# A new order for the opening of a fused attention kernel on one core

### Which function is being tuned?

```python
xn = layernorm(x)
q, k, v = xn @ Wq, xn @ Wk, xn @ Wv            # (2048, 1024), heads of 64
logits = q @ k.T / 8 + causal                  # for each head
x = x + concat(softmax(logits) @ v) @ Wo + bo
x_int = clip(round(layernorm(x) / scale), -127, 127)
x = x + (x_int * scale) @ (ternary_weight - 1).T + bias
```

### What does the change do?

The list `BEFORE` is written anew: mostly one other piece stands between every two items, unit 0 comes after the third k and q, and the values get entries of their own. The statistics of blocks 1 to 3 are taken ahead of the low part of the first turn. The first k and q, the second k and two later q go to named banks. The ternary weight is turned early, in a bank of `st_1`. The first split of the weights moves from VectorE to GpSimd, behind the constant rows. The spare copies of k and q for GpSimd get a part of `yT` each instead of sharing `recip`, and `yT` is cleared after the last of them. The rows of a shift go in two transfers instead of eight, in all pairs.

```diff
...
 BEFORE = [
-    ("ln", 0), ("turn", 0), ("k", 0), ("ln", 1), ("end", "k", 0), ("q", 0), ("turn", 1), ("v", 0),
-    ("end", "q", 0), ("items", 0, 8), ("shift", 0), ("v", 1), ("turn", 2), ("k", 1), ("end", "k", 1),
-    ("turn", 3), ("q", 1), ("end", "q", 1), ("unit", 0), ("k", 2), ("items", 8, 14), ("q", 2),
-    ("items", 14, 16), ("end", "k", 2), ("unit", 1), ("end", "q", 2), ("items", 16, 20), ("unit", 2), ("v", 2),
-    ("items", 20, 26), ("unit", 3), ("shift", 1), ("v", 3), ("items", 26, 32), ("k", 3), ("end", "k", 3),
-    ("q", 3), ("unit", 4), ("end", "q", 3), ("items", 32, 34), ("v", 4), ("items", 34, 40), ("v", 5),
-    ("items", 40, 44), ("unit", 5), ("v", 6), ("items", 44, 48), ("v", 7), ("items", 48, 52), ("sum", 0),
-    ("items", 52, 56), ("end", "sum", 0), ("unit", 6), ("items", 56, 57), ("unit", 7), ("items", 57, 59),
-    ("items", 59, 60),
+    ("ln", 0), ("stats", 1), ("turn", 0), ("roots", 1), ("k", 0), ("q", 0), ("norm", 1), ("end", "k", 0),
+    ("turn", 1), ("v", 0), ("end", "q", 0), ("k", 1), ("tw", 0), ("items", 0, 4), ("q", 1), ("items", 4, 8),
+    ("end", "k", 1), ("turn", 2), ("v", 1), ("shift", 0), ("end", "q", 1), ("turn", 3), ("k", 2), ("items", 8, 10),
+    ("q", 2), ("items", 10, 12), ("end", "k", 2), ("items", 12, 14), ("unit", 0), ("end", "q", 2),
+    ("items", 14, 16), ("v", 2), ("items", 16, 18), ("unit", 1), ("values", 0), ("items", 18, 20), ("v", 3),
+    ("items", 20, 22), ("unit", 2), ("values", 1), ("items", 22, 24), ("k", 3), ("items", 24, 26), ("shift", 1),
+    ("unit", 3), ("values", 2), ("end", "k", 3), ("items", 26, 28), ("q", 3), ("items", 28, 30), ("end", "q", 3),
+    ("items", 30, 32), ("values", 3), ("items", 32, 34), ("v", 4), ("items", 34, 36), ("unit", 4),
+    ("items", 36, 38), ("v", 5), ("items", 38, 40), ("unit", 5), ("values", 4), ("items", 40, 42), ("v", 6),
+    ("items", 42, 44), ("v", 7), ("items", 44, 46), ("unit", 6), ("values", 5), ("items", 46, 48), ("sum", 0),
+    ("items", 48, 54), ("end", "sum", 0), ("unit", 7), ("items", 54, 60),
 ]
 EARLY_ITEMS = [k for e in BEFORE[:BEFORE.index(("unit", 0))] if e[0] == "items" for k in range(e[1], e[2])]
-BESIDE = [e for e in BEFORE[:BEFORE.index(("unit", 1))] if e[0] == "q"]
+FIRST_BANK = {("k", 0): "max_0", ("q", 0): "max_1", ("k", 1): "st_1b", ("q", 1): "o", ("q", 2): "o"}
+BESIDE = [e for e in BEFORE if FIRST_BANK.get(e) == "o"]
 POOL_HELPS = [e for e in BEFORE if e in [(kind, c) for kind in "kq" for c in range(2, BLOCKS)]]
...
         ACC_POOL = [PER_BLOCK * (b + 1) - 1 for b in range(BLOCKS)]
         ACC_POOL0 = [sum(ACC_POOL[:b]) for b in range(BLOCKS)]
         ACC_POOL_PAIR = sum(ACC_POOL)
-        QY_DMAS = 16 * (2 + 2 * PER_BLOCK)
+        QY_DMAS = 16 * 4
         def is_shared(pair, b):
...
         def before_prev(n):
-            beside = BEFORE[n] in BESIDE
             for e in reversed(BEFORE[:n]):
-                if e[0] in EVENT_KINDS and (e in BESIDE) == beside:
+                if e[0] in EVENT_KINDS and FIRST_BANK.get(e) == FIRST_BANK.get(BEFORE[n]):
                     return e[0], Pair(0), e[1]
         def bank(kind, pair, arg):
-            return o_ps if pair.is_first and (kind, arg) in BESIDE else misc
+            named = {"max_0": max_ps[0], "max_1": max_ps[1], "st_1b": st_ps[1][:, 1, :], "o": o_ps}
+            return named[FIRST_BANK[kind, arg]] if pair.is_first and (kind, arg) in FIRST_BANK else misc
+        def spare(e):
+            n = POOL_HELPS.index(e)
+            return yT[:, BLOCK * n:BLOCK * (n + 1)]
         def item_bank(pair, k):
...
                 sp.dma_start(ya[0:HEAD, :].bitcast(F32), qa[0:HEAD, at].bitcast(F32)).then_inc(qy_in[b % 2], 16)
                 sp.dma_start(yb[HEAD:P, :].bitcast(F32), qb[HEAD:P, at].bitcast(F32)).then_inc(qy_in[b % 2], 16)
                 wait(sp, drained["shift"], pair.count(BLOCKS, b + 1))
-                for r in range(PER_BLOCK):
-                    cols = slice(P * r, P * (r + 1))
-                    sp.dma_start(ya[HEAD:HEAD + 1, cols].bitcast(F32), rows[r:r + 1, :].bitcast(F32)
-                                 ).then_inc(qy_in[b % 2], 16)
-                    sp.dma_start(yb[0:1, cols].bitcast(F32), rows[PER_BLOCK + r:PER_BLOCK + r + 1, :].bitcast(F32)
-                                 ).then_inc(qy_in[b % 2], 16)
+                sp.dma_start(ya[HEAD:HEAD + 1, :].rearrange("p (r c) -> p r c", c=P).bitcast(F32),
+                             rows[0:PER_BLOCK, :].rearrange("r (o c) -> r o c", o=1).bitcast(F32)
+                             ).then_inc(qy_in[b % 2], 16)
+                sp.dma_start(yb[0:1, :].rearrange("p (r c) -> p r c", c=P).bitcast(F32),
+                             rows[PER_BLOCK:2 * PER_BLOCK, :].rearrange("r (o c) -> r o c", o=1).bitcast(F32)
+                             ).then_inc(qy_in[b % 2], 16)
             x_dram = x.rearrange("o (t p) d -> p (o t) d", p=P)
             for c in range(BLOCKS):
...
                 if e[0] == "turn":
                     c = e[1]
                     pe.wait_ge(xn_done, c + 1)
+                    if c == 2:
+                        pe.wait_ge(twt_done, 1)
+                    elif c == 3:
+                        pe.wait_ge(drained["k"], 2)
                     for r in range(PER_BLOCK):
...
                     pe.wait_ge(xlo_done, 2)
+                    pe.wait_ge(drained["k"], 1)
                     for k in range(e[1], e[2]):
...
                         pe.wait_ge(consts, 3)
+                        pe.wait_ge(max_taken, len(EARLY_ITEMS))
+                    elif e[1] == 1:
                         pe.wait_ge(xlo_done, BLOCKS)
-                        pe.wait_ge(max_taken, len(EARLY_ITEMS))
                     scores(Pair(0), e[1])
-                    if e[1] == 1:
+                elif e[0] == "values":
+                    if e[1] == 0:
                         event_gone(pe, BESIDE[-1][0], Pair(0), BESIDE[-1][1])
-                    if 0 < e[1] < FIRST - 1:
-                        values(Pair(0), e[1] - 1)
+                    values(Pair(0), e[1])
                 elif e[0] in EVENT_KINDS:
...
                     event(e[0], Pair(0), e[1], before_prev(n))
-                if e == ("turn", BLOCKS - 1):
+                elif e[0] == "tw":
                     pe.wait_ge(tw_done, 1)
-                    pe.wait_ge(max_taken, max([e[2] for e in BEFORE[:n] if e[0] == "items"]))
-                    pe.transpose(max_ps[0][:, 0:P], tw_f[:, :], ident[:, :]).then_inc(twt_turned, 1)
-                    pe.wait_ge(twt_done, 1)
+                    pe.transpose(st_ps[1][:, 0, 0:P], tw_f[:, :], ident[:, :]).then_inc(twt_turned, 1)
             pe.wait_ge(consts, 4)
             def step(pair, s):
...
             act.activation(warm[:, :], eps[:, :], ACT.Sqrt)
             for e in BEFORE:
                 if e[0] == "ln":
-                    take_root(slice(PER_BLOCK, TILES) if e[1] else slice(0, PER_BLOCK), e[1] + 1)
+                    take_root(slice(0, PER_BLOCK), 1)
+                elif e[0] == "roots":
+                    take_root(slice(PER_BLOCK, TILES), 2)
                 elif e[0] == "turn":
                     c = e[1]
                     act.wait_ge(xt_turned, c + 1)
...
                     event(e[0], Pair(0), e[1])
                     if e in POOL_HELPS:
-                        n = POOL_HELPS.index(e)
-                        if n:
-                            act.wait_ge(drained[POOL_HELPS[n - 1][0]], POOL_HELPS[n - 1][1] + 1)
-                        act.copy(recip[:, :], bank(e[0], Pair(0), e[1])[:, :]).then_inc(spare_full, 1)
-                if e == ("turn", 3):
+                        act.copy(spare(e), bank(e[0], Pair(0), e[1])[:, :]).then_inc(spare_full, 1)
+                elif e[0] == "tw":
                     act.wait_ge(twt_turned, 1)
-                    act.copy(twT[:, :], max_ps[0][:, 0:P]).then_inc(twt_done, 1)
+                    act.copy(twT[:, :], st_ps[1][:, 0, 0:P]).then_inc(twt_done, 1)
             def step(pair, s):
                 now, u = at_step(pair, s)
...
                 ins.then_inc(chain, 1)
                 dve.wait_ge(chain, steps[0])
-            def measure(ts):
+            def add_stats(ts):
                 for t in ts:
                     ins = dve.bn_stats(stats[:, t, :], x_sb[:, t, :])
                 link(ins)
+            def aggregate(ts):
                 for t in ts:
                     ins = dve.bn_aggr(mean_var[:, t, :], stats[:, t, :])
                 ins.then_inc(var_done, 1)
+            def measure(ts):
+                add_stats(ts)
+                aggregate(ts)
             def invert_roots(tiles, n):
...
                     measure(range(PER_BLOCK))
                     invert_roots(range(PER_BLOCK), 1)
                     normalise(dve, range(PER_BLOCK)).then_inc(xn_done, 1)
-                    split_weights(dve, Pair(0))
-                elif e[0] == "ln":
+                elif e[0] == "stats":
                     for c in range(1, BLOCKS):
```

(39 more changed lines are left out.)

### What does the profiler show before the change?

One profiled execution on the slowest core, in us unless ns is written; L12 is line 12 of the kernel. 1 busy time (PEld: TensorE's weight loads), 2 busy tenths in 40 slices (PEclk: granted clock), 3 DMA queues, 4 the chain that ended last, 5 costly groups with the idle time before them and its releaser, 6 DMA issues.

```text
span 942.9 us, 13023 instructions
## 1 busy us (share of the span) xinstructions
PE 865.0 (92%) x3929; PEld 508.9 (54%) x3929; DVE 753.2 (80%) x1771; ACT 413.1 (44%) x605; POOL 498.6 (53%) x474
## 2 busy tenths in 40 slices
PE   4778999999999999999999999999999999978873
PEld 2444555555656555556565555556565555545432
DVE  7546889869887889879887888889887988779484
ACT  2522454345544543445543453455444444435241
POOL 5533645665466545665367446664466436645350
PEclk9968999999999999999999999999999999999886
DMA  3110211101100111110000120111000120100000
GB/s 92 34 22 2 48 23 56 24 21 23 34 6 18 47 29 52 23 37 17 23 13 12 48 79 2 23 43 30 6 16 23 23 79 1 23 12 1 23 0 22
DMA packets 27908, 26.27 MB, mean 28 GB/s; under 512 B 11200, under 2 KB 19136, under 8 KB 27328
## 3 DMA queue, kind: packets, MB, share of 16 engines
q1 hardware_dynamic: 27840, 25.46, 10.9%
HBM read 3.28 MB, written 1.05 MB: 5 GB/s over the span
## 4 chain that ended last, share of the span: by engine, by line
PE 64%; DVE 17%; issue 8%; ACT 4%; POOL 3%; POOLq 0%; DVEq 0%; ACTq 0%
PE o_ps L623 18%; PE max L586 13%; PE st L602 10%; PE st L605 10%; DVE part_max L837 5%; PE misc L560 3%; POOL acc L1098 2%; PE misc L539 2%; ACT probs L727 2%; PE misc L520 1%; DVE acc L864 1%; DVE ky_1a L789 1%; PE misc L507 1%; DVE recip L812 1%; DVE misc L820 1%
## 5 line engine op out<-in xcount | busy, mean ns | idle before, releaser
L1098 POOL TENSOR_TENSOR acc<-acc,probs 128x512 f32<-128x512 f32 (+5 forms) x256 | 339.7, 1327 | 218.2 <-ACT probs L727 203.0
L727 ACT ACTIVATE probs<-st 128x1024 f32<-128x1024 f32 (+1 forms) x320 | 280.8, 896 | 388.7 <-PE st L605 387.1
L837 DVE TENSOR_REDUCE part_max<-max 128x1 f32<-128x512 f32 x384 | 254.4, 683 | 51.0 <-PE max L586 47.0
L623 PE MATMUL o_ps<-probs,v 128*64 128x512 f32 (+3 forms) x1280 | 274.6, 548 | 2.2 <-POOL probs L1073 1.0
L868 DVE TENSOR_TENSOR acc<-acc,probs 128x512 f32<-128x512 f32 (+1 forms) x192 | 154.6, 805 | 5.0 <-ACT probs L727 3.2
L623 PEld LDWEIGHTS o_ps<-probs,v 128*64 128x64 f32 x1280 | 77.8, 137 | 131.2 <-issue 92.6
L1094 POOL TENSOR_TENSOR acc<-probs 128x512 f32<-128x512 f32 (+2 forms) x32 | 54.0, 1687 | 114.7 <-ACT probs L727 114.7
L1073 POOL TENSOR_SCALAR_AFFINE_SELECT probs<-probs 128x256 f32<-128x256 f32 x128 | 61.0, 477 | 65.7 <-ACT probs L727 63.7
L842 DVE TENSOR_REDUCE part_max<-max 128x1 f32<-128x256 f32 (+1 forms) x188 | 76.6, 407 | 16.7 <-PE max L586 16.3
L843 DVE CUSTOM_DVE_ANT_0 junk<-max,mask_qk 128x128 f32<-128x128 f32 x252 | 70.5, 280 | 7.7 <-PE max L586 6.7
L602 PE MATMUL st<-qx_1a,kx_1a 128*128 128x512 f32 (+2 forms) x160 | 61.5, 385 | 2.4 <-issue 2.4
(11 more groups left out here) (161 smaller groups left out, 1369.1 us busy)
## 6 DMA issues: line engine op xcount, KB each, us to landing
v<-xn SPq DMA_DIRECT2D x4, 1024.0 KB, 5.2
kx_0a<-kx_0a SPq DMA_DIRECT2D x16, 128.0 KB, 2.2
kx_0b<-kx_0b SPq DMA_DIRECT2D x16, 128.0 KB, 2.3
kx_1a<-kx_1a SPq DMA_DIRECT2D x16, 128.0 KB, 2.2
kx_1b<-kx_1b SPq DMA_DIRECT2D x16, 128.0 KB, 2.3
x_sb<-in_L_attn_x SPq DMA_DIRECT2D x4, 256.0 KB, 4.5
qy_0a<-qx_0a SPq DMA_DIRECT2D x8, 128.0 KB, 2.2
qy_0b<-qx_0b SPq DMA_DIRECT2D x8, 128.0 KB, 2.3
```

What stands on the lines that cost most here:

```text
L623: mm = pe.matmul(o_ps[HEAD * h:HEAD * (h + 1), c0:BLOCK], v_sb[pair.parity][:, j, HEAD * h:HEAD * (h + 1)], probs[u % RING][:, h, c0:BLOCK ...
L727: act.activation(probs[u % RING][:, :, c0:BLOCK], st_ps[u % 2][:, :, c0:BLOCK], ACT.Exp, scale=SCALE).then_inc(probs_done, 1)
L837: dve.tensor_reduce(part_max[:, b, row, ch:ch + 1], logits[:, :], AX.X, ALU.max).then_inc(max_taken, 1)
L1098: pool.tensor_tensor(to[:, :, c0:BLOCK], to[:, :, c0:BLOCK], probs[u % RING][:, heads, c0:BLOCK], ALU.add).then_inc(acc_pool, 1)
```

### What were the times without the change?

| | before |
|---|---|
| median of 3 runs | 939.0 us (936.93 to 945.23) |
| profiled execution, its own time | 944.65 us |
| span of that execution in the trace | 942.9 us |
| PE busy | 865.0 us (92%) |
| DVE busy | 753.2 us (80%) |
| POOL busy | 498.6 us (53%) |
| ACT busy | 413.1 us (44%) |
| PE's part of the chain that ended last | 64% |
| DVE's part of the chain | 17% |

### Faster or slower?

The edit saved 1.6% of the run time.

| | before | changed |
|---|---|---|
| median | 940.16 us (936.93 to 945.23, 4 runs) | 926.18 us (924.15 to 926.83, 4 runs) |
| ratio | | 0.984, 95% interval 0.981 to 0.9871 |
| span of the profiled execution | 942.9 us | 922.4 us |
| scores of unit 9 (just behind the reordered part) start at | 95.85 us | 80.78 us |
| VectorE busy up to there | 57.15 us | 57.19 us |

What follows compares the result with a forecast made beforehand. It took TensorE's progress through the opening of about 100 us as what counts: 7.2 us of waits removed net, plus about 2 us of clock, less 1 us for reappearing waits, gave 8 us, 939.0 to 931 us, range 920 to 942.

Steps and rivals of the forecast that it cites:

- The term for row maxima: In the opening, TensorE's thirteen waits for a row maximum cost 6.4 us; another piece between two items hides perhaps half, 3.2.
- the dip: Granted clock of 0.50 to 0.65 from 50 to 70 us, priced at 4.4 and 2.7 us; a third, about 2, counted.
- Fewer shift transfers move nothing: Claim that fewer transfers for the rows of a shift move nothing that TensorE waits for; no gain counted.
- The wait behind the spare copy: In the opening, TensorE's waits of 2.0 and 0.9 us go with an own place per block; 1.5 us counted.
- The head: Opening up to the first unit: gains of 2.0 and 1.5 us, less 1.0 us before the first projection.
- the second block's input: TensorE's second wait for normalised input, 3.5 us, shortens because statistics are taken earlier; 2.0 us counted.
- the turned ternary weight: In the opening, TensorE's wait of 1.5 us for it goes, as that transpose sits earlier in the queue.
- later first projection: Weight split on GpSimd behind four memsets and low part behind the statistics: an estimated 1.0 us lost before it.
- The strongest way to the other side: Later first units and more early items backlog ScalarE and GpSimd, lower clock lasts twice as long: 946 us; slower chance 0.08.
- waits that reappear: Allowance of 1 us taken off the summed gain for waits of the opening that come back.

### Why was the prediction right in direction and range, and short in size?

It said 931 us, 920 to 942. Measured were 926.18 us and 14.0 us less, where it had 8. Its larger chance, 0.50, stood on a change within 1%, and 0.42 on the faster by over 1% that came.

**The main cause.** The work ahead of the steady loop consists of "items" (matmuls whose row maxima VectorE takes) and of other pieces: projections to k, q and v, and "units" of scores and values. The new later order, mostly one other piece behind every two items, brings 9.0 of the 14.0 us: with the old order put back from the first unit on, and all else as changed, the kernel took 935.2 us against 926.2. Most of that is not TensorE's clock. With matmuls whose results nobody reads added to hold the clock up (0.98 on average up to the end of the reordered part in both, where without them it was 0.85 in the old order and 0.94 in the new), the old order took 932.2 us and the new one 924.0, 8.2 apart without an overlap; taking for the old order the one execution that had a high clock without them, 930.6, it is 6.6. What the order removes is the two engines taking turns. In a run of items VectorE sets the pace and TensorE waits; in the pieces between runs TensorE sets it, and VectorE waited up to 7.0 us at a stretch, against 2.1 in the new order. VectorE's work up to unit 9, just behind the reordered part, is 57.2 us in both kernels, and the time around it fell from 95.9 to 80.8 us. Which of the moves inside the new order counts most was not tested.

The Trainium skill, "Perfetto Trace Analysis", section "Optimization Strategy", says that a kernel whose busiest engine changes over time may gain by interleaving those regimes. This case agrees, with 6.6 to 8.2 us where the clock is held up in both orders.

**The term for row maxima was mis-sized.** It took TensorE's 6.4 us of waits for maxima and halved them to 3.2. Those waits fell by 1.6 us only, to 4.8, of which 2.6 are one new wait for VectorE's first division, while the order brought 6.6 to 8.2 us with the clock up. The step that failed was to count the waits of one engine. The stretches of half clock hid others: there the matmuls are so slow that VectorE is no longer waited for, though time is lost all the same. VectorE's own waits between unit 0 and unit 9, 7.0 and 3.9 us among them, showed the loss.

**The clock was rightly called a second cause, and its size came out by luck.** The prediction priced the dip at 7 us of busy time and counted a third of it, 2, without a reason for the third. The old order's half clock costs 3.1 us by the medians (935.2 to 932.2 with it held up), or 4.7 by one execution. But the new order keeps some, mostly at 72 to 80 us behind the wait of 2.6 us for VectorE: nine added matmuls there brought unit 9 forward by 2.3 us in the trace, and the median from 926.2 to 924.0, though those runs overlap. So the clock's net part in the later order is about 1 to 2.5 us. Busy time at the half clock is not time lost: when 9.9 us of it went in the old order with the clock held up, 4.5 came back as time without real work. What the half clock before 29 us costs stays open: filling TensorE's waits there in the kernel before gave 938.2 against 939.5 us, an interval that holds no change, and 1.6 us in the trace, but the clock fell again from 18 to 24 us. The Trainium skill, "TensorE: Matmul & The Clock Gate", section "What's actually happening", states an idle level of 1.2 GHz and a busy level of 2.4 GHz. The trace agrees: matmuls of 512 columns start 0.43 us apart at one and 0.23 to 0.24 at the other.

**"Fewer shift transfers move nothing" was wrong.** With the eight transfers for each shift put back in place of two the changed kernel took 929.6 us, 3.4 more, and no run overlapped. The traces place 0.5 us of it ahead of unit 9 and 1.9 in the steady loop, where TensorE waits at the scores in that kernel and in the one before (1.2 us in two waits each) and in the changed one does not; that the transfers are what it waits for there is argued, as the trace names no releaser. The rest lies in the last stretch, which scatters. The prediction looked only at the opening, and took 99.40 busy of 100 us in one stretch for the whole loop. And in the opening too the transfers set when unit 0 can start, once TensorE gets there sooner: with eight it started at 31.8 us and was held by the last of them (the kernel before with its early waits filled), with two at 28.1 (the new head with the old later order).

**The wait behind the spare copy was put down to the wrong thing.** The prediction credited an own place for each block's spare copy with 1.5 us. With those places, but the old order, the wait of 2.0 us at the last q stood unchanged: TensorE needs the PSUM bank read out, not the place. The order removed it, down to 0.8.

**The head was credited with too little.** The forecast was a net 2.5 us: 2.0 for the second block's input, 1.5 for the turned ternary weight, less 1.0 for a later first projection. With the new head, two transfers and the old later order, unit 0 starts at 28.1 us instead of 32.8, with the same work ahead of it. The second block's transposes waited 0.4 instead of 3.5 us, but start only 0.5 earlier, as the first transpose came 1.9 us later and the first projection 2.6. The other 4.2 us lie behind them: the wait of 1.5 us for the turned ternary weight went, as forecast; the matmuls ran at the full level from about 18 us on, not from 29; and two transfers let unit 0 start before eight would have landed. These runs do not split the 4.2 us among the three. By the medians head and transfers together bring 4.3 us (939.5 to 935.2).

**The cost of the later first projection, set at 1.0 us, was 2.6, and of another kind.** The weight split on GpSimd, behind its memsets, was not what it waited for. 0.9 us are the first normalisation, which took 3.14 us instead of 1.11 while GpSimd worked: with split and memsets back in their old places it was 1.11 again and the projection started at 11.7 instead of 12.6 us. The other 1.8 us, against 9.9 in the kernel before, are the low part behind the statistics, which the prediction had named. The 0.9 us cost the kernel nothing in the end: put back, the second normalisation took 1.92 us instead of 1.12 beside the same memset, and the kernel 926.3 us, no change. The Trainium skill, "SBUF — State Buffer", section "Who interferes with whom", says that VectorE in a two-port mode, which a `tensor_scalar` can enter, and GpSimd exclude each other on a shared pair of ports. The trace agrees that they slow each other, 3.14 against 1.11 us; that it is this pair of ports no run here shows.

The strongest way to the other side, a backlog on ScalarE and GpSimd and a longer half clock, did not come: the mean clock on record up to unit 9 rose from 0.88 to 0.94. The 1 us set aside for waits that reappear was short: one of 2.6 us for VectorE's division and one of 1.6 us at unit 0 are new.

### What carries over to other kernels?

Where two engines hand work to each other, read the waits of both. A stretch in which each has long waits for the other is serial, and mixing in the other pieces can be worth more than the busier engine's waits say; here 6.6 to 8.2 us, where 3.2 were counted. Price a slow clock by a run that holds it up, not by its busy time; here 9.9 us of busy time were 5.4 us of time in the trace and 3.1 by the medians. And hold it up in both kernels that are compared: the new one may have a slow stretch too. And look for small periodic waits in the whole loop, not in one stretch of it, before calling transfers free.

### What did the runs show of the hardware?

The record of the granted clock says 1.00 for the first 20 us of the changed kernel, but its matmuls say otherwise (start, duration):

```profile
14.02 0.63 PE L515 MATMUL max<-xT_hi,w_split 128*128 128x512 f32 x1
14.44 0.63 PE L516 MATMUL max<-xT_lo,w_split 128*128 128x512 f32 x1
...
18.73 0.39 PE L516 MATMUL st<-xT_lo,w_split 128*128 128x512 f32 x1
18.96 0.40 PE L517 MATMUL st<-xT_hi,w_split 128*128 128x512 f32 x1
```

They start 0.42 us apart at 14 us and 0.23 at 18.7: TensorE ran at its lower level until about 17.5 us, and until about 29 us in the kernel before, where the record also says 1.00. At 28 to 31 us of the changed kernel record and matmuls agree on the lower level (0.50, and 0.43 us apart). So the mean clocks of a stretch that begins at 0 read too high. In the opening the distance of like matmuls is the better clock. A memset of GpSimd, a cast and a subtraction nearly tripled four instructions of VectorE that ran beside them (3.14 against 1.11 us), and a memset alone, which only writes, took them from 1.12 to 1.92 us. And the kernel before spreads over 935.7 to 945.2 us with mean clocks of 0.966 to 0.984, and its runs at 0.98 still take 936 to 941 us, 10 to 14 us more than the changed kernel at 0.977: this too fits a clock that is the smaller cause.
